# Graph attention with nucleus selection: the spread of the logits taken from queries times the sum of keys

### Which function is being tuned?

```python
def _adj_from_feats(Xa, W1, W2, W3):
    Q = Xa @ W1
    K = Xa @ W3
    logits = Q @ W2 @ K.T / TAU
    idx = jnp.argsort(-logits, axis=1)
    vals = jnp.take_along_axis(logits, idx, axis=1)
    csum = jnp.cumsum(jax.nn.softmax(vals, axis=1), axis=1)
    k_i = jnp.sum(csum < P_NUC, axis=1) + 1
    ranks = jnp.arange(logits.shape[1])[None, :]
    keep_sorted = ranks < k_i[:, None]
    inv = jnp.argsort(idx, axis=1)
    keep = jnp.take_along_axis(keep_sorted, inv, axis=1)
    masked = jnp.where(keep, logits, -jnp.inf)
    return jax.nn.softmax(masked, axis=1)
h = jnp.maximum(_layernorm(x, axis=-1), 0.0)
S = S + jnp.eye(n, dtype=X.dtype)
Rf = S / jnp.clip(S.sum(axis=1, keepdims=True), 1e-12)
Rb = S / jnp.clip(S.sum(axis=0), 1e-12)[:, None]
for s in range(STEPS):
    A = _adj_from_feats(Xa, W1, W2, W3)
    Xf = Rf @ Xf
    Xb = Rb @ Xb
    Xa = A @ Xa
    Z = Z + (Xf @ U1[s] + Xb @ U2[s] + Xa @ U3[s])
Y = X + Z
```

### Which lines change?

The spread of a row's logits was had from a second exponential pass at half scale. It is now the difference of the log of the sum of exponentials and the row's mean logit, and this mean is the product of the row's query with the sum of all keys, made by two matmuls with two columns each; VectorE sums the keys while they are projected. Each tile has one ScalarE pass fewer in both stages. In stage 0 the second point is set by ScalarE and the third by VectorE; GpSimd only sums columns. The Sign pass of a point now comes ahead of its Relu pass. The list of stage 0 has five rounds of eight where it had four, and the rule that places the cut has other constants. The load of a tile's query is moved one tile earlier, and the preparation of the node parts is reordered.

```diff
-ROUNDS_OF_8 = (4, 6)
+ROUNDS_OF_8 = (5, 6)
 NSEG = 16
 SEG = N // NSEG
 PAD = 8
-NEAR = 0.6
+NEAR = (0.8, 0.6)
...
-PASSES = tuple(2 + 2 * n for n in POINTS)
-PASS_AT = ((0, 1, 2, 3, 5, 6), (0, 1, 2, 3, 4, 5, 6, 7))
+PASSES = tuple(1 + 2 * n for n in POINTS)
+SHARE = (0.95, 0.9)
+PASS_AT = ((0, 2, 3, 4, 5), (0, 1, 2, 3, 4, 5, 6))
...
-            def newton(u, b, e):
-
-                goal, mass, move, slope, grow = (step[:, k:k + 1] for k in range(5))
-                pool.wait_ge(passes_done, passed(u, 0) + (4 + 2 * e))
-                carry_wait()
-                seq.mark(pool.tensor_scalar(goal, sums[:, b, 0:1], P_NUC, None, ALU.mult))
-                seq(pool.tensor_scalar(mass, signs[:, b, e:e + 1], 0.5, AIMS[0][e] + N / 2, ALU.mult, ALU.add))
-                seq(pool.tensor_scalar(mass, mass, points[:, b, e:e + 1], relus[:, b, e:e + 1], ALU.mult, ALU.add))
-                seq(pool.tensor_scalar(move, mass, goal, rates[:, b:b + 1], ALU.subtract, ALU.mult))
-                seq(pool.tensor_scalar(move, move, 1.0, -1.0, ALU.min, ALU.max))
-                seq(pool.tensor_scalar(slope, move, 0.5, 1.0, ALU.mult, ALU.add))
-                seq(pool.tensor_scalar(grow, slope, move, 1.0, ALU.mult, ALU.add))
-                if e == 0:
-                    seq.mark(pool.tensor_scalar(points[:, b, 1:2], grow, points[:, b, 0:1], BELOW_1, ALU.mult, ALU.min))
-                    pool.tensor_scalar(minus[:, 1:2], grow, minus[:, 0:1], -BELOW_1, ALU.mult, ALU.max).then_inc(point_set, 1)
-                else:
-                    pool.tensor_scalar(points[:, b, 2:3], grow, points[:, b, 1:2], BELOW_1, ALU.mult, ALU.min).then_inc(search_done, 1)
-                seq.renew()
-
-            def tile0(t, b, last=False):
-                if not last:
-                    add_columns(t + LEADS[0], range(5))
-                    newton(t + 2, (b + 2) % BUFS, 0)
-                    add_columns(t + LEADS[0], range(5, NPIECE))
-                    newton(t + 2, (b + 2) % BUFS, 1)
-                elif t + 2 < T:
-                    newton(t + 2, (b + 2) % BUFS, 0)
-                    newton(t + 2, (b + 2) % BUFS, 1)
-
-            pool.wait_ge(q_done, NGROUP)
+            pool.wait_ge(wq_full, 1)
+            pool.wait_ge(affine_ready, PARTS)
             add_columns(0, range(NPIECE))
-            for u in range(1, LEADS[0]):
-                newton(u - 1, u - 1, 0)
-                add_columns(u, range(RING))
-                newton(u - 1, u - 1, 1)
-                add_columns(u, range(RING, NPIECE))
-            tile0(0, 0)
-            tile0(1, 1)
-            for i in range(BODY):
-                for k in range(2, BUFS + 2):
-                    tile0(i * BUFS + k, k % BUFS)
-            for t in range(T - 3, T):
-                tile0(t, t % BUFS, last=True)
+            for u in range(1, T):
+                add_columns(u, range(NPIECE))
...
+            def read_means(nth, first, n):
+
+                act.wait_ge(mean_full, nth)
+                act.activation(means[:, 2 * first:2 * first + 2 * n], means_at[:, 0:2 * n], ACT.Copy).then_inc(mean_read, 1)
+
+            read_means(1, 0, BUFS)
...
                 if k == 0:
                     act.wait_ge(negmax_ready, t + (T * s + 1))
-                    q(act.activation(half, negmax[:, b:b + 1], ACT.Copy, scale=0.5))
-                    if not isinstance(t, int) or t + s > 0:
-                        act.wait_ge(passes_done, done)
-                    act.activation(dump[:, :], probs[:, b, :], ACT.Exp, bias=half, scale=-0.5,
-                                   accum_out=z_half).then_inc(passes_done, 1)
-                elif k == 1:
-                    act.wait_ge(passes_done, done)
                     act.activation(probs[:, b, :], probs[:, b, :], ACT.Exp, bias=negmax[:, b:b + 1], scale=-1.0,
                                    accum_out=z).then_inc(passes_done, 1)
                     act.wait_ge(passes_done, done + 1)
-                    q(act.activation(guess[:, 0:2], sums[:, b, :], ACT.Ln, scale=1.0 / N))
-                    q.mark(act.activation(spread, guess[:, 1:2], ACT.Identity, scale=-2.0, bias=log_z))
+                    q(act.activation(log_z, z, ACT.Ln, scale=1.0 / N))
+                    q(act.activation(gain, means[:, 2 * b:2 * b + 1], ACT.Identity, scale=1.0 / N, bias=negmax[:, b:b + 1]))
+                    q.mark(act.activation(spread, gain, ACT.Identity, scale=-1.0, bias=log_z))
                     q(act.activation(neg_log_z, log_z, ACT.Identity, scale=-1.0, bias=fixed[:, 1:2]))
-                    q(act.activation(log_spread, spread, ACT.Ln, scale=1.0, bias=fixed[:, 0:1]))
+                    q(act.activation(log_spread, spread, ACT.Ln, scale=SHARE[s] / 2, bias=fixed[:, 0:1]))
                     q.mark(act.activation(root, log_spread, ACT.Exp, scale=0.5))
                     q(act.activation(rate, log_spread, ACT.Exp, scale=0.5, bias=neg_log_z))
                     q(act.activation(lead, root, ACT.Identity, scale=-QUANTILE, bias=log_z))
+                    q.mark(act.activation(point0, spread, ACT.Identity, scale=SHARE[s], bias=lead))
+                    q(act.activation(points[:, b, 0:1], spread, ACT.Exp, scale=SHARE[s], bias=lead))
+                    q.mark(act.activation(minus[:, 0:1], points[:, b, 0:1], ACT.Copy, scale=-1.0))
+                    q.mark(act.activation(next1, root, ACT.Identity, scale=-2 * P_NUC / DENSITY, bias=point0))
                     if s:
-                        q.mark(act.activation(point0, spread, ACT.Identity, scale=2.0, bias=lead))
-                    q(act.activation(points[:, b, 0:1], spread, ACT.Exp, scale=2.0, bias=lead))
-                    q.mark(act.activation(minus[:, 0:1], points[:, b, 0:1], ACT.Copy, scale=-1.0))
-                    if s:
-                        q.mark(act.activation(next1, root, ACT.Identity, scale=-2 * P_NUC / DENSITY, bias=point0))
                         q.mark(act.activation(next2, root, ACT.Identity, scale=-4 * P_NUC / DENSITY, bias=point0))
                     q.wait()
                 else:
                     act.wait_ge(passes_done, done)
-                    if s == 0 and e and k % 2 == 0:
-                        act.wait_ge(point_set, t + 1)
-                    func, into = ((ACT.Relu, relus), (ACT.Sign, signs))[k % 2]
+                    func, into = ((ACT.Sign, signs), (ACT.Relu, relus))[k % 2]
                     act.activation(dump[:, :], probs[:, b, :], func, bias=minus[:, e:e + 1],
                                    accum_out=into[:, b, e:e + 1]).then_inc(passes_done, 1)
-                    if s and k % 2 and e < 2:
+                    if k % 2 == 0 and e < POINTS[s] - 1:
                         log_next = (next1, next2)[e]
                         point = points[:, b, e + 1:e + 2]
+                        aim = 2 + e if s else 5
                         act.wait_ge(passes_done, done + 1)
-                        q(act.activation(left, signs[:, b, e:e + 1], ACT.Identity, scale=0.5, bias=fixed[:, 2 + e:3 + e]))
+                        q(act.activation(left, signs[:, b, e:e + 1], ACT.Identity, scale=0.5, bias=fixed[:, aim:aim + 1]))
                         q(act.activation(gain, left, ACT.Identity, scale=points[:, b, e:e + 1], bias=relus[:, b, e:e + 1]))
-                        if e == 0:
+                        if e == 0 and s:
                             q.mark(act.activation(next2, gain, ACT.Identity, scale=rate, bias=next2))
                         q(act.activation(left, gain, ACT.Identity, scale=rate, bias=log_next))
                         q(act.activation(left, left, ACT.Relu, scale=-1.0, bias=fixed[:, 4:5]))
...
+            def key_mean(s, b, place):
+
+                into = means_at[:, 2 * place:2 * place + 2]
+                pe.wait_ge(key_summed, s + 1)
+                nc.tensor.matmul(into, q_tile[:, b, 0, :], key_sum[:, :], start=True, stop=False)
+                return nc.tensor.matmul(into, q_tile[:, b, 1, :], key_sum[:, :], start=False, stop=True)
+
+            def first_means(s):
+                for u in range(BUFS):
+                    pe.wait_ge(q_loaded[u], 16 + loads(u, s) * 16)
+                    ins = key_mean(s, u, u)
+                ins.then_inc(mean_full, 1)
...
+                        if k + 1 == NTB and remain > 3:
+                            pe.wait_ge(q_loaded[b], (nth + 1) * 16 + loads(b, s) * 16)
+                            key_mean(s, b, 0).then_inc(mean_full, 1)
...
+                dve.wait_ge(k_done, G + 1)
+                seq.mark(v.reduce_sum(key_sums[:, g:g + 1], k_stack[:, kcols].bitcast(F32), AX_X))
+
+            def sum_keys():
+
+                seq.wait()
+                seq(v.reduce_sum(key_sums[:, NGROUP:NGROUP + 1], key_sums[:, 0:NGROUP], AX_X))
+                v.tensor_copy(key_sum[:, :], key_sums[:, NGROUP:NGROUP + 1].to_broadcast([P, 2])).then_inc(key_summed, 1)
...
+                def newton(b, q):
+
+
```

(82 more changed lines are left out.)

### What did one profiled run look like?

How to read it: one execution, slowest core, us unless ns; L and a number is a source line. 1 busy time by engine, 2 the same in 40 slices (tenths; PEclk the granted TensorE clock), 3 DMA queues, 4 the chain that set the end, 5 groups by cost and what they waited for, 6 DMA issues and landing times.

```text
span 3218.9 us, 40854 instructions
## 1 busy us (share of the span) xinstructions
PE 2982.8 (93%) x12036; PEld 2080.2 (65%) x12036; DVE 2580.1 (80%) x7750; ACT 2382.0 (74%) x2920; POOL 1338.4 (42%) x2143
## 2 busy tenths in 40 slices
PE   5799954999999999889999999999999999999997
PEld 3688843887788877654446666666666666666665
DVE  3577788777777777635629999999999999999995
ACT  4777743777777777738548888888888888888881
POOL 0676671777667766403521222322322322323223
PEclk8999987999999999999999999999999999999999
DMA  4221110121211121020011111111111111111110
GB/s 148 78 70 62 60 39 28 57 63 58 63 60 57 58 65 57 14 73 18 24 54 48 57 52 57 57 50 57 57 50 58 53 52 60 50 57 56 50 56 27
DMA packets 126024, 177.81 MB, mean 55 GB/s; under 512 B 13232, under 2 KB 60144, under 8 KB 125680
## 3 DMA queue, kind: packets, MB, share of 16 engines
q1 hardware_dynamic: 124896, 173.98, 17.2%
q10 hardware_dynamic: 784, 0.23, 0.0%
HBM read 157.38 MB, written 16.78 MB: 54 GB/s over the span
## 4 chain that ended last, share of the span: by engine, by line
DVE 42%; ACT 18%; issue 17%; PE 14%; POOL 7%; DMA 0%; DVEq 0%; ACTq 0%; POOLq 0%; SPq 0%
ACT dump L648 10%; DVE scratch L1223 6%; DVE scratch L1183 5%; DVE shared L1188 4%; DVE scratch L1142 4%; PE acc L843 4%; POOL minus L436 4%; ACT probs L625 4%; DVE probs L1025 3%; PE sx L820 3%; PE sx L894 2%; PE acc L894 2%; DVE shared L1197 2%; DVE shared L1195 2%; ACT xt L670 1%
## 5 line engine op out<-in xcount | busy, mean ns | idle before, releaser
L648 ACT ACTIVATE dump<-probs,minus 128x4096 int8<-128x4096 f32 x320 | 1184.7, 3702 | 201.7 <-POOL minus L436 201.2
L843 PE MATMUL acc<-nodes,xt 128*128 128x256 f32 x4096 | 986.7, 383 | 71.5 <-ACT xt L670 67.3
L843 PEld LDWEIGHTS acc<-nodes,xt 128*128 128x128 f32 x4096 | 770.0, 191 | 299.1 <-ACT xt L670 104.3
L820 PE MATMUL sx<-big,adj_ring 128*128 128x512 f32 x2048 | 917.5, 594 | 9.4 <-DVE parts L1044 8.2
L820 PEld LDWEIGHTS sx<-big,adj_ring 128*128 128x128 f32 x2048 | 372.0, 190 | 401.3 <-issue 387.1
L670 ACT ACTIVATE xt<-tr 128x512 f32<-128x512 f32 x512 | 297.7, 591 | 358.9 <-PE tr L832 334.8
L820 PE MATMUL sx<-nodes,adj_ring 128*128 128x257 f32 x2048 | 486.6, 383 | 16.9 <-DMA adj_ring<-adj_t_dram 16.3
L820 PEld LDWEIGHTS sx<-nodes,adj_ring 128*128 128x128 f32 x2048 | 374.5, 191 | 67.8 <-DMA adj_ring<-adj_t_dram 15.2
L832 PE MATMUL tr<-ident,probs 128*128 128x128 f32 x2048 | 308.8, 274 | 79.1 <-DVE small L1334 79.0
L414 POOL TENSOR_TENSOR parts<-adj_ring 128x256 f32<-128x256 f32 x256 | 310.6, 1213 | 167.3 <-DVE probs L1000 76.7
L1025 DVE TENSOR_SCALAR_CACHE_REDUCE probs<-logits 128x1024 f32<-128x1024 f32 x256 | 305.1, 1221 | 56.9 <-PE logits L807 55.1
(11 more groups left out here) (284 smaller groups left out, 3746.4 us busy)
## 6 DMA issues: line engine op xcount, KB each, us to landing
adj_ring<-adj_t_dram SPq DMA_DIRECT2D x512, 256.0 KB, 2.7
q_dram<-probs SPq DMA_DIRECT2D x32, 256.0 KB, 2.5
q_tile<-q_dram SPq DMA_DIRECT2D x64, 128.0 KB, 2.7
nodes<-x_in_dram SPq DMA_DIRECT2D x4, 1024.0 KB, 10.6
base_dram<-parts SPq DMA_DIRECT2D x32, 128.0 KB, 1.7
parts<-base_dram SPq DMA_DIRECT2D x32, 128.0 KB, 2.2
x_in<-x_in_dram SPq DMA_DIRECT2D x32, 128.0 KB, 2.0
out_dram<-x_in SPq DMA_DIRECT2D x32, 128.0 KB, 2.9
```

What stands on the lines that cost most here:

```text
L648: act.activation(dump[:, :], probs[:, b, :], func, bias=minus[:, e:e + 1], accum_out=into[:, b, e:e + 1]).then_inc(passes_done, 1)
L820: ins = nc.tensor.matmul(sx[:, 0:width], adj_ring[:, k % RING, c, :], src[:, ch, 0:width], start=ch == 0, stop=ch == T - 1)
L843: ins = nc.tensor.matmul(acc[:, 0:D], xt[:, k % 2, j * P:(j + 1) * P], nodes[:, ch, 0:D], start=ch == 0, stop=ch == T - 1)
```

### How long did it take before?

| what | value |
|---|---|
| median of 3 runs | 3219.94 us (3219.05 to 3221.55) |
| the profiled execution's own time | 3220.73 us |
| its span in the trace | 3218.9 us |
| busy: PE, DVE, ACT, POOL | 2982.8, 2580.1, 2382.0, 1338.4 us |
| start of L436 in three successive tiles of stage 0 | 701.80, 739.69, 777.59 us (37.9 apart) |
| runs of `resolve` (L1266, a line that only it reaches) | 1, at 509.1 us |
| chain that ended last, by engine | DVE 42%, ACT 18%, issue 17%, PE 14%, POOL 7% |

### What happened to the run time?

Faster: a run takes 5.2% less time than it did.

The changed kernel takes 3053.97 us (3052.28 to 3055.18), against 3220.18 us before: a ratio of 0.9483, 95% interval 0.9467 to 0.9500. The profiled execution spans 3052.5 us, where the one before spanned 3218.9.

What follows compares the result with a forecast made beforehand. Stage 0's loop of passes, GpSimd's steps and copies was taken as the bound, then TensorE. 3220 - 45 (tiles) - 9 (start) + 5 (stage 1) = 3171 us, predicted as 3170, range 3090 to 3190.

Steps and rivals of the forecast that it cites:

- the resolution: Stage 0, one tile's selection resolved by full passes, TensorE waiting 71.5 us; kept in the sum, one chance in three of avoiding it.
- an exact tie: Stage 0 selection: would bring the full-pass resolution back; the reason for giving its avoidance only one chance in three.
- The tile's gain: Stage 0: each tile falls from 37.9 to 36.4 us; 1.5 us times 30 is 45 us saved.
- the start: Ahead of the stage 0 loop: fewer start passes and an earlier column sum give another 8 to 10 us.
- stage 1: Second stage: one more wait in placing the cut and the sums of keys cost VectorE 3 to 6 us in all.
- the forecast's own case without the resolution: Whole kernel: a fifth round and another cut may avoid stage 0's full passes, then about 3098 us; one chance in three.
- The side: Whole kernel: the change makes it faster, chance 0.88; same 0.03, slower 0.09.
- The bound: Stage 0: the loop of passes, GpSimd's steps and copies sets 37.9 us; afterwards TensorE bounds, taken as 36.4 us per tile.
- GpSimd's 4.56 us instruction: Stage 0: part of GpSimd's Newton step, which the change takes out of the loop that sets the tile's period.
- The danger on the other side: Cruder spread, or a cut letting more candidates into one segment, causes one or two more resolutions, 72 us each; 3243 with one.
- fewer start passes: Ahead of the stage 0 loop: with an earlier column sum, expected to give another 8 to 10 us.
- ScalarE's lost pass: Stage 1: the removed pass is off the path, with TensorE busy 496.6 and VectorE 480.7 of 500 us.

### Why was the forecast right on the side and wrong in size?

**The main cause.** The 166 us come chiefly from two faults of the kernel before that the change happened to remove, both in stage 0. One was a tile whose selection had to be resolved by full passes: 71.8 us. The other was a collision of two instructions, a tiny one of GpSimd and a full pass of VectorE, in 28 of the 32 tiles: 60.2 us. The run that shows both is the kernel before with nothing but the new list and cut rule, whose fifth round also ends the collision: it keeps the half-scale exponential pass and GpSimd's Newton steps and takes 3083.4 us, with 1073.9 us from its first to its last tile copy in stage 0, where the changed kernel has 1076.0 and the kernel before 1215.1. What the change is named for, the spread from queries times the sum of keys, brought stage 0 no lower than this.

**The steps that failed.** The forecast of 3171 us saved 117 us too little. The largest part, 71.8 us, is the resolution: the sum left it in place, with one chance in three for the other outcome, on the ground that an exact tie would bring it back. The rest are sizes. The tile's gain was set at 45 us and measured 60.2, the last three steps gave 7.1 us that the sum left out, the start gave 18.8 us where 9 were set, and stage 1 became 9.5 us faster where 5 us slower were set. So even the forecast's own case without the resolution, 3098 us, lay 44 us too high, and the range ended at 3090. The side was right, but partly by luck: much of the gain in the tile was put down to work removed, and it was a collision.

**The bound was read rightly, its size was not.** The forecast said that the loop of ScalarE and GpSimd sets 37.9 us and that TensorE bounds it next, at 36.4 us. TensorE does bound it next, busy for 198.09 of 200 us, but the tile takes 35.75 us. The forecast had read 189.0/200 x 37.9 = 35.8 us as TensorE's busy time in a tile and gone 0.6 us above it. There was no room for that: the same matmuls fit into tiles of 35.37 us in the kernel before once its collision was gone, and into 35.17 us where GpSimd set the points without the pass. So part of the 35.8 us that the trace counted as busy was not needed.

The 7.1 us of the last three steps are not the collision's. It does not occur there, and in the three variants of the kernel before that are free of it they take 82.2 to 83.6 us, not less than the 81.7 before. In the changed kernel they take 74.6 us, with the pass put back 78.3 and with GpSimd's steps put back 80.8, so both removals count there.

**GpSimd's 4.56 us instruction was taken for work.** The forecast priced it as something that the change removes. It writes one number per partition and takes 0.29 us when left alone. In the trace it begins at 739.66 us and ends at 744.22; VectorE's masking pass runs from 739.67 to 744.14. ScalarE, which needs the number, had then waited 6.69 us. Exchanging it with the instruction ahead of it, with no work added or removed, took the tile from 37.90 to 35.37 us and the kernel from 3217.8 to 3149.2 us. Adding a round of VectorE work of about 0.7 us did the same, since it moved the pass behind the instruction. The Trainium skill says this in "SBUF — State Buffer", section "Who interferes with whom": a VectorE instruction with two inputs in SBUF contends with a GpSimd instruction that reads SBUF, and the loser blocks fully. The trace agrees: the pass reads the probabilities twice, and the GpSimd instruction beside it takes 4.56 us instead of 0.29. Which of the two is held up cannot be read off their recorded starts: GpSimd's is the earlier by 0.01 us.

**The resolution.** It was given one chance in three to go, with 3098 us if it did. It went, for 71.8 us against the 72 forecast. The reason given for low odds was that an exact tie would bring it back. It was no tie: with the new list and cut rule and all else as before it was gone, while a longer list alone, with the cut where it was, left it in place. By the code a tie at the threshold is counted with either cut. In the changed kernel with the old list length and constant that tile was not resolved either, though another was, so the new points may have been enough for it too. The odds should have been split by cause, since a tie and a badly placed cut answer differently to this change. The danger on the other side was real: GpSimd's old steps behind the new, cruder first point gave three resolutions and 3265.8 us, slower than the kernel before, and the changed kernel with the old list length and constant gave one and 3114.8 us. Why the new first point does badly with the old steps was not tried.

**The start.** Set at 8 to 10 us, it gave 18.8. The first logits matmul starts at 64.55 us after the change and at 78.26 before, 13.7 us of the 18.8; the forecast had not priced the reordered preparation. The forecast's own reason, fewer start passes, is worth little: with the pass put back the start is 2.7 us longer, but the first logits matmul is already 2.3 us later there (66.83 us), ahead of any exponential pass. What makes up the other 5.1 us is open.

**Stage 1.** Forecast 3 to 6 us slower, it is 9.5 us faster. The step that failed is that ScalarE's lost pass is off the path there. With the pass put back into the changed kernel, the 31 tiles take 1484.2 us and not 1471.3. The busy shares before, 496.6 of 500 us on TensorE and 480.7 on VectorE, pointed to the wrong engine. The chain of work shows it: from 2000 to 2900 us it ran through VectorE alone in the kernel before and with the pass put back, and through TensorE alone in the changed kernel, which is busy 500.0 of 500 us in steps of 48.73 us. So the pass lengthens VectorE's steps to about 49.1 us, above what TensorE needs. How a pass of ScalarE does that is open; the traces show no wait of VectorE for it.

**The half-scale pass in stage 0.** It is not free either, but its price hangs on the points being set by ScalarE. Put back into the changed kernel it costs 37.32 - 35.75 = 1.57 us a tile, because ScalarE is then busy for 21.7 of 22.6 us in a row ahead of a copy for which TensorE waits. In the kernel before, where GpSimd sets the points, the tile is 35.37 us with the pass in it, once the collision is gone. So leaving out the pass paid for moving the points to ScalarE: without that saving the changed kernel's tile would have come down to 37.32 us only.

**The clock.** TensorE's mean granted clock rose from 0.978 to 0.991 of full speed. It was at half speed from 455.6 to 527.5 us before, during the resolution, and TensorE was busy for only 4.5 of these 71.9 us. That is no cause of its own: the long step, 109.7 us, is longer than an ordinary one by 71.8 us, and TensorE's wait is 71.5 of these.

### What carries over to other kernels?

A tiny instruction that a trace shows with the duration of a large one beside it is waiting, not working; look at what runs beside it and ends with it, and first try to put the write that another engine awaits ahead of its neighbours. When an algorithm has a costly fallback, count how often it ran in the trace and name its possible causes one by one before giving odds. Here a change of constants was worth more than a removed pass. A saving that comes from removing a collision is not a saving of the removed work, and a run that only shifts the collision tells the two apart.

### What did the runs show of the hardware?

The kernel ran into the collision and stayed in it. The second and third time that it ran, GpSimd's instruction started 3.85 and 1.49 us ahead of the nearest of VectorE's passes and took 0.29 us; the 28 times that followed, the two starts lay within 0.02 us of each other, and the instruction took 4.54 to 4.56 us. VectorE's own pass took 4.47 us beside it. In the kernel with five rounds the pass started while a column sum of GpSimd was already running, and it took 4.56 us. More VectorE work, about 0.7 us a tile, made the tile 2.5 us shorter. ScalarE's pass and VectorE's pass do not slow each other: side by side, as from 745.73 us in the kernel with the two instructions exchanged, they take 3.71 and 4.47 us, and VectorE's takes 4.47 us too where ScalarE stands still beside it, as from 739.67 us in the kernel before.
